# First entry of a fused attention and expert block: mask loaded ahead of the query weights, low halves behind the query split, first values behind two maxima units, more clock-keeping

## The chip, the cores and the metric

One Trainium2 chip, 8 cores, one program on all of them. Each core computes 8 of the 64 batch entries; nothing is exchanged between cores. The metric is the device time in microseconds of the slowest core: 267.04 us, median of 3 runs (266.28 to 268.15).

## The reference, cut to what matters

```python
# x (64, 256, 256), ctx (64, 120, 256), mask (64, 256, 120), all float32; mask is boolean
n  = layernorm(x)
kp, qp, vp = ctx @ Wk + bk, n @ Wq + bq, ctx @ Wv + bv     # 16 heads of 16
att = einsum(qp, kp) / sqrt(16); att = where(causal & mask, att, -1e9); att = softmax(att)
x  = x + tanh(g_xattn) * ((att @ vp) @ Wo + bo)
n2 = layernorm(x); g = n2 @ w_router; p = softmax(g); top 2 of 16 experts, 32 slots each
x  = x + tanh(g_ffn) * sum over the two of p_k * (silu(slots @ w_gate) * (slots @ w_fc)) @ w_proj
```

## The kernel before, in words

Attention runs entry by entry over b = 0 to 7, experts follow in two groups of four entries. Every engine has an instruction list written by hand (a function `step(b)` per engine, and a head of its own in front of it for entry 0), and semaphores tie the lists together. An engine never passes an instruction that waits, so the order in these lists sets what waits for what.

The head for entry 0 is what the change touches. SyncE issues the loads in one queue: x, the identity, the context, the key weights and bias, the query weights, the mask, the causal table, the query bias, the value weights and bias, then entry 1 (`load(1)`), the gates and further tables.

- TensorE: `keep_warm(8)` (8 matmuls on a tile of ones, L1144), the key projection and the transposes of the normed x (`turn_inputs(0)`, L1122 and L1137), `keep_warm(2)`, the query projection straight from the staged weights (L1451), the transposes of the keys (L1174), `keep_warm(3)`, the transposes of the queries in two halves (`turn_q(0, t)`, L1188), the value projection (L1122 again), then `step(0)`. A step begins with `maxima(b, (0, 1))`: masked scores of eight heads (L1206 and L1210), of which VectorE takes the row maxima (L739). There are eight such units per entry.
- VectorE: moments and norm of x (L697 to L707), the key bias (`bias_k`, L755) and split (L767), the query bias (`bias_q`, L774), `rows(0)` (is any key allowed, L729, and from it the scale of the queries, L731), the query split (`split_q`: L781 and four of L789), half of the keys' block layout (L796, L797), moments and norm of entry 1, the value bias (`bias_v(0)`, L762), then `step(0)`. In the split, `qcat` is the query in a high and a low part, rows_qy the projected query.
- GpSimd: the power for the norm (L358, L360), `allowed(b)` (mask times causal table, L338 to L341, in one buffer, so that entry b + 1 waits for `rows(b)` and `mask_rows(b)`), the low halves of the key and query weights (L438, L440), `mask_rows(b)` (L350, L352: the additive mask for the maxima and scores), the low half of the value weights (L445), `low_context(1)` (L365), `mask_rows(1)`, and `with_bias(0)` (L373: xb, the residual's x plus bias). Low halves are used from entry 1 on.
- ScalarE: copies and casts out of PSUM, among them the split of the keys (`split_k`, L500) and the turned maxima (L514) that all scores wait for. In `step(0)` it also issues the loads of entry 2, ahead of both: x(2) waits for `with_bias(0)`, since it overwrites x(0), and the mask of entry 2 goes behind it.

```python
def step(b):                       # ScalarE, in this order
    inputs_turned(b + 1)           # entry 0: then the shift table, L610
    load(b + 2)                    # waits xb(b); L473, L475, L480
    split_k(b + 1); heads_turned(b - 1); shifts(b); exps(b, range(2)); split_q(b + 1)
```

## Time and profile before

| what | us |
|---|---|
| median of 3 runs (range) | 267.04 (266.28 to 268.15) |
| the profiled execution | 267.55 |
| its span on the slowest core, core 3 | 265.7 |
| spans of the eight cores | 262.3, 265.3, 265.1, 265.7, 261.9, 260.3, 262.3, 258.6 |
| busy on core 3: TensorE, VectorE, ScalarE, GpSimd | 241.9 (91%), 206.8, 130.8, 97.3 |

Rows of the profile read: start in microseconds from the core's first instruction, duration, engine, line of the kernel, operation, output<-inputs, shapes, how many instructions the row merges, and in brackets the idle time of the engine ahead of it with what ended it. PE is TensorE, DVE VectorE, ACT ScalarE, POOL GpSimd; ACTq is ScalarE's queue issuing a transfer. A merged row's time runs from its first start to its last end.

### The profile page before, as it was taken

The page shows a single profiled execution, that of the slowest core. Times are in us where ns is not written, and L with a number is a line of the kernel's source. Part 1 is how long each engine was busy: PE and PEld are TensorE (multiplying, and loading weights), DVE is VectorE, ACT ScalarE, POOL GpSimd, SP SyncE. Part 2 cuts the span into 40 slices and gives each one's busy share as a digit, 9 for nine tenths or more (in the row PEclk, how much of TensorE's full clock was granted, in tenths as well). Part 3 has the DMA queues.
Part 4 walks back from the last instruction along what each step waited for, and adds up shares of the span by engine and source line. Part 5 has one row for each costly group of instructions (what it writes and reads, how often), then busy time and mean ns, then how long its engine had stood idle before and what let it go on. Part 6 is the DMA issues. An engine that isn't in the chain of part 4 may idle for free. (4 is left out here: it accounts for less than half of the span.)

```text
span 265.7 us, 5276 instructions; the slowest of 8 cores (258.6 to 265.7 us)
## 1 busy us (share of the span) xinstructions
PE 241.9 (91%) x2035; PEld 198.8 (75%) x2035; DVE 206.8 (78%) x471; ACT 130.8 (49%) x263; POOL 97.3 (37%) x143
## 2 busy tenths in 40 slices
PE   5848799989999999999998998999999898996994
PEld 1636688968988978978976986878987577972773
DVE  2298979879899899897899897655678894953755
ACT  2345185386395495485493393474243452144310
POOL 5294444045146246244244030100133088673320
PEclk9976999999999999999999999999999999999799
DMA  6871266443442533002000000000000585226235
GB/s 136 137 179 28 49 169 139 128 122 54 120 131 59 136 109 65 0 0 64 5 0 1 2 0 2 0 2 0 0 2 0 150 164 135 61 57 188 65 99 197
DMA packets 24823, 19.64 MB, mean 74 GB/s; under 512 B 4192, under 2 KB 24032, under 8 KB 24800
## 3 DMA queue, kind: packets, MB, share of 16 engines
q1 hardware_dynamic: 18896, 13.42, 20.3%
q10 hardware_dynamic: 4944, 3.28, 5.9%
q0 software_dynamic: 960, 2.62, 3.9%
q8 instruction: 16, 0.26, 0.4%
q14 instruction: 7, 0.06, 0.1%
HBM read 14.60 MB, written 4.72 MB: 73 GB/s over the span
## 5 line engine op out<-in xcount | busy, mean ns | idle before, releaser
L739 DVE TENSOR_REDUCE shiftq<-ps_max 128x4 fp32r<-128x480 f32 x64 | 39.0, 651 | 5.8 <-PE ps_max L1210 5.7
L1210 PE MATMUL ps_max<-kbd,qT 128*128 128x240 f32 x128 | 33.1, 368 | 0.0
L379 POOL TENSOR_TENSOR veps<-mv,epst 128x2 f32<-128x2 f32 x8 | 1.6, 196 | 72.9 <-DVE mv L702 72.9
L1206 PE MATMUL ps_max<-maskneg,bigident 128*128 128x480 bf16 x64 | 24.4, 382 | 2.5 <-DVE shiftq L739 2.5
L1210 PEld LDWEIGHTS ps_max<-kbd,qT 128*128 128x128 f32 x128 | 25.4, 199 | 1.3 <-issue 0.3
L1387 PE MATMUL ps_out<-wp,hid 128*32 128x256 f32 x256 | 18.6, 414 | 3.9 <-DVE kcat L964 2.0
L519 ACT ACTIVATE work<-ps_score 120x512 f32<-120x512 f32 x32 | 17.6, 612 | 6.6 <-PE ps_score L1236 6.6
L1188 PEld LDWEIGHTS ps_in<-ident_r,qcat 128*128 128x128 f32 x128 | 12.7, 145 | 9.7 <-DVE qcat L789 6.3
L532 ACT CAST qT<-ps_in 128x512 fp32r<-128x512 f32 x32 | 17.5, 605 | 2.4 <-PE ps_in L1188 2.3
L1188 PE MATMUL ps_in<-ident_r,qcat 128*128 128x128 f32 x128 | 15.0, 263 | 3.5 <-DVE qcat L789 3.3
L519 ACT ACTIVATE work<-ps_max 120x512 f32<-120x512 f32 x32 | 17.7, 625 | 0.0
L1387 PEld LDWEIGHTS ps_out<-wp,hid 128*32 128x32 f32 x256 | 8.3, 115 | 12.0 <-ACT xnT L601 2.5
L1249 PE MATMUL ps_out<-work,vext 120*32 120x256 f32 x256 | 16.9, 384 | 0.0
L1235 PE MATMUL ps_score<-qT,kbd 128*120 128x256 f32 x64 | 16.3, 288 | 0.6 <-ACT shiftT L514 0.6
L1235 PE MATMUL ps_max<-qT,kbd 128*120 128x256 f32 x64 | 16.6, 293 | 0.0
L1236 PE MATMUL ps_max<-shiftT,shift 128*120 128x256 f32 x64 | 15.9, 280 | 0.0
L1236 PE MATMUL ps_score<-shiftT,shift 128*120 128x256 f32 x64 | 15.8, 280 | 0.0
L1272 PE MATMUL ps_out<-back_rows,turn_rows 128*128 128x256 f32 x64 | 15.1, 379 | 0.0
L514 ACT CAST shiftT<-ps_max 128x256 fp32r<-128x256 f32 x16 | 5.2, 376 | 19.9 <-PE ps_max L1219 19.9
L500 ACT CAST kcat<-in_rows 120x512 fp32r<-120x512 f32 x8 | 5.0, 620 | 20.3 <-DVE in_rows L755 15.1
L789 DVE SCALAR_TENSOR_TENSOR qcat<-rows_qy,qscale,qcat 128x256 fp32r<-128x256 f32 x32 | 14.3, 506 | 0.0
L707 DVE TENSOR_SCALAR turn_rows<-xin,mv,rstd 128x256 f32<-128x256 f32 x16 | 11.7, 770 | 2.5 <-POOL rstd L360 1.2
(216 smaller groups left out, 670.4 us busy)
## 6 DMA issues: line engine op xcount, KB each, us to landing
wg<-in_L_ffn_w_gate SPq DMA_DIRECT2D x4, 512.0 KB, 5.4
wf<-in_L_ffn_w_fc SPq DMA_DIRECT2D x4, 512.0 KB, 7.2
wp<-in_L_ffn_w_proj SPq DMA_DIRECT2D x4, 512.0 KB, 8.2
xin<-in_x ACTq DMA_DIRECT2D x6, 256.0 KB, 2.9
out<-x SPq DMA_DIRECT2D x5, 256.0 KB
outputs<-staged SPq DMA_DIRECT2D x2, 512.0 KB, 4.5
out<-x ACTq DMA_DIRECT2D x3, 256.0 KB
in_rows<-in_ctx ACTq DMA_DIRECT2D x6, 120.0 KB, 3.8
```

Source lines behind the costliest of these rows:

```text
L519: nc.scalar.activation(pT[0:S2, 2 * u:2 * u + 2, :], score_banks[u % 4][0:S2, :] .rearrange("p (h t) -> p h t", h=2), ACT.Exp).then_inc(ac ...
L532: nc.scalar.copy(qT[:, 4 * f:4 * f + 4, t * P:(t + 1) * P], ps["in"][f][:, :].rearrange("p (g t) -> p g t", g=4)).then_inc(act_a.sem, 1)
L739: V.tensor_reduce(shiftq[:, s, t, quad // 2, 4 * (quad % 2):4 * (quad % 2) + 4], ps["max"][u % 2][:, 0:4 * SP2].rearrange("p (h k) -> p h ...
L789: ins = V.scalar_tensor_tensor(qcat[:, t, :, r, :], heads(qf[:, t, :]), qscale[:, b % 2, t:t + 1], qcat[:, t, :, 0, :], ALU.mult, ALU.subt ...
L1188: ins = tr(ps["in"][f][:, g * P:(g + 1) * P].bitcast(F32R), flat(qcat[:, t])[:, (4 * f + g) * P:(4 * f + g + 1) * P], ident_r[:, :])
L1206: mm(bank[:, 0:4 * SP2].rearrange("p (h k) -> p h k", h=4), bigident[:, :], maskneg[:, s, t, :].unsqueeze(1).broadcast_to([P, 4, SP2]), st ...
L1210: ins = mm(bank[:, p * 2 * SP2:(p + 1) * 2 * SP2], qT[:, g, t * P:(t + 1) * P], kbd[:, HP * g:HP * (g + 1), :].rearrange("p h k -> p (h k) ...
L1235: mm(dst, kbd[:, h, 0:S2], qT[:, u, :], start=True, stop=False)
L1236: ins = mm(dst, shift[:, h % MH, :], shiftT[:, h // MH, :], start=False, stop=True)
L1249: ins = mm(bank[32 * j:32 * (j + 1), (g % 2) * T:(g % 2 + 1) * T], vext[:, b % 2, 4 * g + j, :], pT[0:S2, 4 * g + j, :], start=True, stop= ...
L1272: ins = mm(ps["out"][1][:, t * C:(t + 1) * C], yT[:, c, t * P:(t + 1) * P], wo[:, c, :], start=c == 0, stop=c == CC - 1)
L1387: ins = mm(ps["out"][f][j * CAP:(j + 1) * CAP, (q % 2) * C:(q % 2 + 1) * C], hid[:, e, b * CAP:(b + 1) * CAP], wp[:, e, :], start=True, st ...
```

## The change

Only the work of entries 0 and 1 in the head and in `step(0)` is reordered, and eleven clock-keeping matmuls are added; no other operation is added or removed.

```diff
@@ SyncE
-            for entry, landed in KEYS + QUERIES[:1]:
+            for entry, landed in KEYS:
                 table([entry], landed)
             sp.dma_start(msk[:, 0], ...)
             table(CAUSAL, causal_in)
-            for entry, landed in QUERIES[1:] + VALUES:
+            for entry, landed in QUERIES + VALUES:
@@ GpSimd
             allowed(0)
-            gp.wait_ge(act_c.sem, act_c.upto("k_hi"))
+            mask_rows(0)
+            gp.wait_ge(act_c.sem, act_c.upto("q_hi"))
+            gp.wait_ge(dve_a.sem, dve_a.upto("qlo1", 0))
             nc.gpsimd.tensor_tensor(wkv[:, 1, :, 0:C], ...)
-            gp.wait_ge(act_c.sem, act_c.upto("q_hi"))
             nc.gpsimd.tensor_tensor(wq[:, 1], ...)
-            mask_rows(0)
-            allowed(1)
             scale_in(1)
             gp.wait_ge(act_c.sem, act_c.upto("v_hi"))
+            gp.wait_ge(dve_a.sem, dve_a.upto("xn", 1))
             nc.gpsimd.tensor_tensor(wkv[:, 1, :, C:2 * C], ...)
             low_context(1)
+            allowed(1)
             mask_rows(1)
@@ VectorE, step(b)
                 if b == 0:
-                    rows(1)
+                    bias_v(0)
                     gated_bias()
                 if cur:
                     maxima(b, (2, 3))
+                if b == 0:
+                    rows(1)
@@ VectorE, head
+            rows(0)
             bias_q(0)
-            rows(0)
             split_q(0)
...
             norm_in(1)
-            bias_v(0)
@@ TensorE, step(b)
                 maxima(b, (0, 1))
+                if b == 0:
+                    pe.wait_ge(wv_in, 16)
+                    project_first(staged_v, 1).then_inc(pe_first.sem, 1)
@@ TensorE, head
-            keep_warm(8)
+            keep_warm(13)
...
-            keep_warm(3)
+            keep_warm(9)
             for t in range(TT):
                 turn_q(0, t)
-            pe.wait_ge(wv_in, 16)
-            project_first(staged_v, 1).then_inc(pe_first.sem, 1)
```

GpSimd's order after `allowed(0)`. The sums of the prediction rest on what runs beside the query split and beside the norm of entry 1. wkv and wq are the weights' low halves, veps and rstd the norm of entry 1, back_rows the allowed keys. Before:

```order
L438 TENSOR_TENSOR wkv<-work,wkv 128x2x256 [waits act_c]
L440 TENSOR_TENSOR wq<-work,wq 128x512 [waits act_c]
L350 TENSOR_TENSOR maskneg<-back_rows,anyk 128x240 [waits dve_r]
L352 TENSOR_TENSOR shiftq<-back_rows,anyk 128x2x120 x2
L338 TENSOR_TENSOR held_gp<-epst,power 128x2 [waits gps_r,dve_r,m_in1]
L339 CAST back_rows<-msk 128x240
L341 TENSOR_TENSOR back_rows<-back_rows 128x240 [waits gps_r]
L358 TENSOR_TENSOR veps<-mv,epst 128x2 [waits dve_n]
L360 TENSOR_TENSOR rstd<-veps,power 128x2 [waits gps_a]
L445 TENSOR_TENSOR wkv<-work,wkv 128x2x256 [waits act_c]
```

After:

```order
L350 TENSOR_TENSOR maskneg<-back_rows,anyk 128x240 [waits dve_r]
L352 TENSOR_TENSOR shiftq<-back_rows,anyk 128x2x120 x2
L440 TENSOR_TENSOR wkv<-work,wkv 128x2x256 [waits dve_a,act_c]
L441 TENSOR_TENSOR wq<-work,wq 128x512
L358 TENSOR_TENSOR veps<-mv,epst 128x2 [waits dve_n]
L360 TENSOR_TENSOR rstd<-veps,power 128x2 [waits gps_a]
L445 TENSOR_TENSOR wkv<-work,wkv 128x2x256 [waits dve_a,act_c]
L365 TENSOR_TENSOR cT<-in_rows,cT 128x240 [waits act_l]
L338 TENSOR_TENSOR held_gp<-epst,power 128x2 [waits gps_r,dve_r,m_in1]
L339 CAST back_rows<-msk 128x240
```

The two low halves moved behind the mask rows and the whole query split, the third behind the norm of entry 1, and `allowed(1)` behind all of it.

VectorE's order from the norm of entry 1 (turn_rows) into `step(0)`; vext is the values with their bias, anyk and qscale belong to `rows(1)`, upper and biases are `gated_bias()`. Before:

```order
L707 TENSOR_SCALAR turn_rows<-xin,mv,rstd 128x256
L762 TENSOR_TENSOR vext<-ps_out,biases 120x16x16 [waits pe_first,bv_in]
L739 TENSOR_REDUCE shiftq<-ps_max 128x4 [waits pe_b] x2
L745 TENSOR_TENSOR xnT<-ps_in,xnT 128x512 [waits act_a]
L729 TENSOR_REDUCE anyk<-back_rows 128x2 [waits gps_r]
L731 TENSOR_SCALAR qscale<-anyk 128x2 [waits dve_r]
L992 CAST upper<-work 128x128 [waits gates_in]
L994 TENSOR_SCALAR biases<-biases,tg_x 128x256 [waits act_c]
L739 TENSOR_REDUCE shiftq<-ps_max 128x4 [waits pe_b] x2
L755 TENSOR_TENSOR in_rows<-ps_in,biases 120x256 [waits pe_a]
```

After:

```order
L708 TENSOR_SCALAR turn_rows<-xin,mv,rstd 128x256
L740 TENSOR_REDUCE shiftq<-ps_max 128x4 [waits pe_b] x2
L746 TENSOR_TENSOR xnT<-ps_in,xnT 128x512 [waits act_a]
L763 TENSOR_TENSOR vext<-ps_out,biases 120x16x16 [waits pe_first,bv_in]
L993 CAST upper<-work 128x128 [waits gates_in]
L995 TENSOR_SCALAR biases<-biases,tg_x 128x256 [waits act_c]
L740 TENSOR_REDUCE shiftq<-ps_max 128x4 [waits pe_b] x2
L730 TENSOR_REDUCE anyk<-back_rows 128x2 [waits gps_r]
L732 TENSOR_SCALAR qscale<-anyk 128x2 [waits dve_r]
L756 TENSOR_TENSOR in_rows<-ps_in,biases 120x256 [waits pe_a]
```

The value bias moved behind the first maxima, and `rows(1)` behind the second pair of maxima.

## Rows read from the trace of the kernel before

**Rows 1.** The page's second part: granted TensorE clock of core 3 in 40 slices.
```profile
PEclk9976999999999999999999999999999999999799
```
**Rows 2.** Spans and mean granted clock by core.
```profile
core 1: 265.3 us, clock 0.994
...
core 3: 265.7 us, clock 0.981
core 4: 261.9 us, clock 0.986
...
core 7: 258.6 us, clock 0.987
```
**Rows 3.** Timeline of core 4, then core 7, TensorE: the first maxima unit of entry 1.
```profile
43.44 0.38 PE L1206 MATMUL ps_max<-maskneg,bigident 128*128 128x480 bf16 x1
...
40.31 0.38 PE L1206 MATMUL ps_max<-maskneg,bigident 128*128 128x480 bf16 x1
```
**Rows 4.** Timeline of core 3, VectorE: first norm, query bias, split, norm of entry 1, `rows(1)`, gated bias.
```profile
6.25 0.74 DVE L707 TENSOR_SCALAR turn_rows<-xin,mv,rstd 128x256 f32<-128x256 f32 x2 [1.19 <-POOL rstd L360]
...
13.08 0.69 DVE L774 TENSOR_TENSOR rows_qy<-ps_in,biases 128x512 f32<-128x512 f32 x1 [0.91 <-PE ps_in L1451]
...
14.61 1.45 DVE L781 TENSOR_SCALAR qcat<-rows_qy,qscale 128x512 fp32r<-128x512 f32 x1
...
15.97 2.65 DVE L789 SCALAR_TENSOR_TENSOR qcat<-rows_qy,qscale,qcat 128x256 fp32r<-128x256 f32 x4
...
22.07 2.00 DVE L707 TENSOR_SCALAR turn_rows<-xin,mv,rstd 128x256 f32<-128x256 f32 x2 [1.14 <-issue]
...
24.44 1.21 DVE L739 TENSOR_REDUCE shiftq<-ps_max 128x4 fp32r<-128x480 f32 x2
...
26.16 0.39 DVE L729 TENSOR_REDUCE anyk<-back_rows 128x2 f32<-128x240 f32 x1
...
26.67 0.64 DVE L992 CAST upper<-work 128x128 bf16<-128x128 f32 x1
```
**Rows 5.** The same for the query split of entry 1.
```profile
36.41 0.47 DVE L781 TENSOR_SCALAR qcat<-rows_qy,qscale 128x512 fp32r<-128x512 f32 x1
...
36.80 1.66 DVE L789 SCALAR_TENSOR_TENSOR qcat<-rows_qy,qscale,qcat 128x256 fp32r<-128x256 f32 x4
```
**Rows 6.** Timeline of core 3, GpSimd.
```profile
11.56 0.66 POOL L338 TENSOR_TENSOR held_gp<-epst,power 128x2 f32<-128x2 f32 x1 [5.41 <-DMA back_rows<-c_causal]
...
14.51 1.27 POOL L440 TENSOR_TENSOR wq<-work,wq 128x512 fp32r<-128x512 f32 x1
...
21.94 1.27 POOL L445 TENSOR_TENSOR wkv<-work,wkv 128x512 fp32r<-128x512 f32 x1
...
28.32 1.29 POOL L373 TENSOR_TENSOR xb<-xin,biases 128x512 f32<-128x512 f32 x1
```
**Rows 7.** Timeline of core 3, ScalarE and its queue in `step(0)`.
```profile
29.65 0.44 ACTq L473 DMA_DIRECT2D xin<-in_x  x1
...
31.58 0.62 ACT L500 CAST kcat<-in_rows 120x512 fp32r<-120x512 f32 x1 [5.22 <-issue]
...
32.72 0.65 ACT L514 CAST shiftT<-ps_max 128x256 fp32r<-128x256 f32 x2 [0.53 <-PE ps_max L1219]
```
**Rows 8.** Timeline of core 3, TensorE: clock-keeping, key projection, query projection, clock-keeping.
```profile
0.98 3.59 PE L1144 MATMUL ps_max<-ones 128*128 128x512 bf16 x8 [0.98 <-POOL ones L426]
7.41 2.03 PE L1122 MATMUL ps_out<-work,in_rows 128*120 128x256 f32 x4 [2.84 <-DMA work<-in_L_xattn_Wk]
...
10.98 1.99 PE L1451 MATMUL ps_in<-work,x 128*128 128x256 f32 x8 [0.19 <-ACT x L495]
...
13.45 0.82 PE L1144 MATMUL ps_max<-ones 128*128 128x512 bf16 x3
```
**Rows 9.** Timeline of core 4, TensorE (query projection), then of core 1, VectorE (query bias).
```profile
11.76 3.75 PE L1451 MATMUL ps_in<-work,x 128*128 128x256 f32 x8 [1.29 <-DMA work<-in_L_xattn_Wq]
...
15.52 0.69 DVE L774 TENSOR_TENSOR rows_qy<-ps_in,biases 128x512 f32<-128x512 f32 x1 [3.73 <-DMA biases<-in_L_xattn_bq]
```

## The prediction

> **What bounds the kernel now.** I read the page's clock line first, then the cores' spans, then the timeline of the first 45 us engine by engine, since the change ends there. The clock line [rows 1] shows TensorE at its higher level (2.4 GHz) except in slices 3 and 4, about 13 to 27 us, and in one slice near the end. The spans [rows 2] with the start of entry 1 [rows 3] show what an early microsecond is worth: from there to the end core 4 takes 261.9 - 43.44 = 218.5 us and core 7 takes 258.6 - 40.31 = 218.3 us, although one begins 3.1 us after the other. So what the head gains or loses reaches the end one for one, and the time is that of the core with the worst head and tail: core 3 at 265.7, core 1 right behind at 265.3.
>
> In the head of core 3 the last wait is VectorE's, not TensorE's [rows 4]: query bias at 13.08, split 14.61 to 18.62, norm of entry 1 at 22.07 to 24.07, maxima at 24.44. From 24.44 a second chain starts, and it is the one I think the change meets: `rows(1)` ends at 26.55 [rows 4], GpSimd then writes mask rows and xb(0), done 28.32 + 1.29 = 29.61 [rows 6], ScalarE's queue issues x(2) at 29.65, and only behind its three issues come the key split (ends 32.20) and shiftT at 32.72 [rows 7], which all scores of entry 0 wait for. ScalarE could have started shiftT about 0.5 us sooner (0.53 idle in that row). Call that the slack.
>
> **The change, part by part, on core 3.**
>
> Loads. The query weights now go behind mask and causal table, so all three together land when the causal table lands now: GpSimd's wait for it ended at 11.56 [rows 6]. The projection, which began at 10.98 [rows 8], begins at about 11.55 and, at 1.99 us, lets the query bias start at 13.55: **0.47 lost**. Mask and table land earlier than now, so `rows(0)` and `mask_rows(0)` fit in VectorE's and GpSimd's idle time ahead of the query bias; I cost them at nothing. If that cover went (projection done first), `rows(0)` would cost the 0.6 us it takes now.
>
> Query split. From bias to split it is now 14.61 - 13.08 = 1.53 us, with `rows(0)` between; without it 0.69 plus a hand-over of 0.1: **0.73 gained**. The split itself takes 18.62 - 14.61 = 4.01 us [rows 4], beside GpSimd's low half of the query weights at 14.51, 1.27 us [rows 6]. The same five instructions of entry 1 take 36.80 + 1.66 - 36.41 = 2.05 us [rows 5], with none of it beside. The change leaves nothing beside it: **1.96 gained**. This is what the Trainium skill, "SBUF — State Buffer", section "Who interferes with whom", says of a VectorE instruction with two SBUF inputs against a GpSimd one that reads SBUF; by that rule, the trace agrees.
>
> Up to the norm of entry 1. From the split's end to the norm it takes 22.07 - 18.62 = 3.45 us. The two low halves now run inside it, 2 x 1.27 = 2.54 us on GpSimd ahead of the norm's power, where VectorE needs 2.31 (22.07 - 1.14 - 18.62) until its moments are done: **0.3 lost**. The norm takes 2.00 us, beside the low half of the value weights at 21.94; free of it 0.74 [rows 4]; the 1.26 between is that GpSimd instruction's 1.27 [rows 6]: **1.26 gained**.
>
> So the norm ends 0.73 + 1.96 + 1.26 - 0.47 - 0.30 = 3.2 us earlier, near 20.9, and the value bias, once ahead of the maxima, no longer holds them.
>
> From there to `rows(1)`. Today the norm's end and the end of `rows(1)`'s reduction are 26.55 - 24.07 = 2.48 us apart, with value bias, two maxima and a low half between. The change puts the gated bias (26.67 to the next maxima, 27.84: 1.17 us) and two more maxima (1.21 less overlap, 1.13) ahead of it. Also the low half of the turned x starts 1.5 us behind the norm, as now, so VectorE idles 0.3 where the value bias stood. That is 1.17 + 1.13 + 0.3 = **2.6 to 2.7 given back**. The reduction ends near 26.05, only 0.5 us earlier, and so do xb(0), the loads of entry 2 and ScalarE's key split. With the slack of 0.5, shiftT starts at most 1.0 us earlier, whatever the maxima gained. A bound for the gated bias: its cast takes 0.64 [rows 4] beside `mask_rows(1)` today, and will run beside `allowed(1)`. If free of GpSimd it might take a third; both instructions together then give 0.8 more. If fully held, nothing more. I take the held end, since GpSimd is busy there in both orders. By the same page and section a cast with SBUF input blocks against GpSimd, so that rule speaks against `allowed(1)` at this place; its price is the 0.8 just named.
>
> Clock-keeping. Five more matmuls at the start: eight took 3.59, 0.45 each at the lower level, so they end by 6.8, ahead of the key weights at 7.41 [rows 8]: nothing if the weights come no sooner, and the key projection may run at the higher level. Six more behind the keys: three took 0.82, at the higher level nine take about 2.1, ending some 2.5 us after the query bias begins, where the turned queries want TensorE at 2.1. That 0.3 is covered, since VectorE reaches the maxima 7 us after the bias. At the lower level nine take 4.0; cover still holds, barely. The queries, units and value projection behind them save at most the difference of levels, all beside VectorE's chain: nothing.
>
> **Sum.** Core 3 gains 0.5 + 0.5 less a tenth for queueing, 0.9: 264.8. Core 1's projection isn't what it waits for: the query bias waits for its own load until 15.52 [rows 9], which keeps its place in the queue. It loses nothing there, but its split stood beside less GpSimd work, so it gains about 0.3 and becomes the slowest at 265.0. The profiled execution took 267.55, 0.5 above the median and 1.85 above its span; 265.0 is 0.7 below 265.7, so from the median of 267.04 it gives **266.3 us**.
>
> **Rivals.**
>
> *The whole head gain goes through.* If the gated bias runs free, and the added early matmuls put the key projection (2.03, about 1.0 at the higher level) and the transposes behind it at the higher level, cores where x was turned late start their projection up to 1 us sooner. For it: the chain of maxima, 3 us earlier, carries most of the TensorE work. Against it: ScalarE's list stands behind xb(0). Price: 0.3 + 0.8 + 1.0 on the slowest core, up to 2.4 in all: about 264.7.
>
> *Slower: the projection waits and runs at the lower level.* On core 4 it waited 1.29 us for its weights and took 3.75 us instead of 1.99 [rows 8, 9]. The change makes every core wait longer for these weights, after TensorE idled. If the clock is at its lower level there, the query bias moves by 1.76 more. Against gains of 0.9 that is a loss of 0.9 on core 3; where the weights land another 0.5 later, or the nine matmuls at 0.45 hold the turned queries back, 1.5. It decides as soon as one slow core meets it. 268.2. For it: core 4. Against it: 13 matmuls at the start leave less idle time ahead. On this the Trainium skill, "TensorE: Matmul & The Clock Gate", section "Part 4: PE-mode transpose", says that transposes don't count as busy for the clock; of the work between key projection and query weights then only two clock-keeping matmuls would hold the level, and the sum would be this rival's.
>
> *Nothing moves.* Another core's late bias load, as core 1's, or a late mask load of entry 2 sets the end: 267.0.
>
> **How the numbers follow.** My forecast 0.53, full gain 0.17, slower 0.17, nothing 0.13. 1% (2.7 us) is about what this measurement can tell from no change. Forecast and "nothing" lie inside it. The full gain crosses it only if every slow core takes all of it, 0.12 with what the forecast's upper bound adds; slower crosses it only if 1.76 meets a weight load over a microsecond late, 0.04. Range: from 264.5, the full gain's value, to 268.3, the slower rival's with its own bound; the tails beyond hold under 0.2.
>
> **What would show it.** Right: on core 3 the split (L782 and L790) in about 2.1 us, the norm of entry 1 in 0.74, the first maxima near 21; and `rows(1)`'s reduction ending near 26, key split and shiftT no more than 1 us earlier than 32.72, with VectorE and TensorE idle ahead of them. Wrong: a query projection of 3 us or more; shiftT earlier by over 1.5 us, which would drop the hand-over at xb(0); the split still at 3 us beside an idle GpSimd; from the first maxima unit of entry 1 to the end other than 218.4 us on undisturbed cores.

## The result, and the profile after

| | before | changed |
|---|---|---|
| median of 20 runs, us (lowest to highest) | 267.65 (266.06 to 270.89) | 266.74 (263.48 to 271.80) |
| ratio, 95% interval | | 0.9941 (0.9915 to 0.9967) |
| profiled execution, us | 267.55 | 266.52 |

Executions in which the cores of a die ran disturbed are left out of this ratio and of every ratio and mean span below, so it isn't that of the medians. It makes 1.6 us gained (0.9 to 2.3): less than the 1% that the prediction named as what this measurement can tell, yet more than nothing, and more than the 0.7 us forecast. The page after is of core 1, that of before of core 3: TensorE's busy time is the same (242.1 against 241.9), VectorE's 202.3 against 206.8, and in the clock line, against [rows 1], slice 4 is no longer at 6, slice 5 now stands at 7, and the dip near the end is gone.

```profile
PE 242.1 (91%) x2046; PEld 198.7 (75%) x2046; DVE 202.3 (76%) x471; ACT 130.8 (49%) x263; POOL 96.6 (36%) x143
...
PEclk9979799999999999999999999999999999999999
```

Spans by core, to be held against [rows 2]:

```profile
core 1: 264.7 us, clock 0.987
...
core 3: 261.8 us, clock 0.992
core 4: 258.0 us, clock 0.998
...
core 7: 262.4 us, clock 0.993
```

Core 3 fell from 265.7 to 261.8 and core 1, as forecast, is now the slowest, but core 7 rose from 258.6 to 262.4. The first maxima unit of entry 1, on TensorE of core 1 and then of core 4, answers to [rows 3]:

```profile
42.71 0.38 PE L1208 MATMUL ps_max<-maskneg,bigident 128*128 128x480 bf16 x1
```
```profile
39.52 0.38 PE L1208 MATMUL ps_max<-maskneg,bigident 128*128 128x480 bf16 x1
```

On core 4 the rest takes 258.0 - 39.52 = 218.5 us, as before; on cores 4 to 7 it is 217.8 to 219.6 (218.3 to 218.5 before). On cores 0 to 3, the slowest core among them, it is 220.6 to 223.0 (221.5 to 223.9 before) and doesn't repeat: core 3's is 0.8 us shorter, and nothing on record ties that to the change. What the change reorders lies ahead of that unit. I describe it for every core by the start of the query bias and by distances from there: to shiftT, to that unit, and two on the way. The middle core's distances stand in the table, core 3's in brackets.

| us | before | changed |
|---|---|---|
| query bias starts, mean of 8 cores | 14.36 | 14.36 |
| the same, earliest and latest core | 12.51, 16.36 | 12.17, 17.86 |
| bias to the end of the norm of entry 1 | 9.75 (core 3: 10.99) | 7.57 (7.84) |
| bias to the end of `rows(1)`'s reduction | 12.24 (13.47) | 11.91 (12.18) |
| bias to shiftT | 18.40 (19.64) | 16.98 (17.23) |
| bias to first maxima unit of entry 1 | 27.57 (28.82) | 26.13 (26.39) |

From the query bias to shiftT five cores gained 1.4 us, cores 4 and 7 gained 1.7 and core 3 gained 2.4. Core 3 had been the worst, as there alone GpSimd's low half of the query weights (14.51, [rows 6]) stood beside the first step of the split, which took 1.45 [rows 4]. On the other seven cores the mask rows stood beside it and it took 0.71 to 0.77; core 0 before:

```profile
14.42 0.71 DVE L781 TENSOR_SCALAR qcat<-rows_qy,qscale 128x512 fp32r<-128x512 f32 x1
```

Ahead of the query bias nothing was gained in the mean, and the spread grew.

VectorE of core 1, to be read against [rows 4] (columns as there):

```profile
16.57 0.69 DVE L775 TENSOR_TENSOR rows_qy<-ps_in,biases 128x512 f32<-128x512 f32 x1 [3.21 <-PE ps_in L1456]
17.37 0.49 DVE L782 TENSOR_SCALAR qcat<-rows_qy,qscale 128x512 fp32r<-128x512 f32 x1
18.05 1.67 DVE L790 SCALAR_TENSOR_TENSOR qcat<-rows_qy,qscale,qcat 128x256 fp32r<-128x256 f32 x4 [0.20 <-ACT qcat L508]
...
23.41 0.74 DVE L708 TENSOR_SCALAR turn_rows<-xin,mv,rstd 128x256 f32<-128x256 f32 x2 [1.38 <-issue]
...
26.51 0.26 DVE L993 CAST upper<-work 128x128 bf16<-128x128 f32 x1
26.69 0.34 DVE L995 TENSOR_SCALAR biases<-biases,tg_x 128x256 f32<-128x256 f32 x1
26.95 1.21 DVE L740 TENSOR_REDUCE shiftq<-ps_max 128x4 fp32r<-128x480 f32 x2
28.09 0.38 DVE L730 TENSOR_REDUCE anyk<-back_rows 128x2 f32<-128x240 f32 x1
```

Against core 3 before, the first step of the split takes 0.49 instead of 1.45 and its four others 1.67 instead of 2.65, the norm 0.74 instead of 2.00, and the gated bias' cast 0.26 instead of 0.64. GpSimd of the same core, against [rows 6]: the low halves stand behind the split and the norm, and xb(0) ends at 31.48.

```profile
19.86 1.29 POOL L440 TENSOR_TENSOR wkv<-work,wkv 128x512 fp32r<-128x512 f32 x1 [4.96 <-DVE qcat L790]
...
24.29 1.27 POOL L445 TENSOR_TENSOR wkv<-work,wkv 128x512 fp32r<-128x512 f32 x1 [0.97 <-DVE turn_rows L708]
...
30.18 1.30 POOL L373 TENSOR_TENSOR xb<-xin,biases 128x512 f32<-128x512 f32 x1
```

ScalarE of the same core, against [rows 7]:

```profile
31.52 0.44 ACTq L474 DMA_DIRECT2D xin<-in_x  x1
32.00 0.47 ACTq L476 DMA_DIRECT2D msk<-in_mask_BxSxS_bf  x1
32.51 0.48 ACTq L481 DMA_DIRECT2D in_rows<-in_ctx  x1
33.03 0.62 ACT L501 CAST kcat<-in_rows 120x512 fp32r<-120x512 f32 x1 [6.60 <-issue]
33.55 0.64 ACT L515 CAST shiftT<-ps_max 128x256 fp32r<-128x256 f32 x2
```

shiftT no longer has idle time ahead of it: it stands right behind the key split, which stands behind the three issues, which stand behind xb(0). Before, 0.53 of idle time stood there, ended by TensorE's turned maxima. The wait that ends last has changed hands.

TensorE of core 3, against [rows 8], then of core 1, then of core 7:

```profile
6.28 1.10 PE L1124 MATMUL ps_out<-work,in_rows 128*120 128x256 f32 x4 [0.39 <-DMA work<-in_L_xattn_Wk]
...
9.84 1.97 PE L1456 MATMUL ps_in<-work,x 128*128 128x256 f32 x8 [1.59 <-DMA work<-in_L_xattn_Wq]
```
```profile
12.94 3.52 PE L1456 MATMUL ps_in<-work,x 128*128 128x256 f32 x8 [3.64 <-DMA work<-in_L_xattn_Wq]
```
```profile
14.35 3.40 PE L1456 MATMUL ps_in<-work,x 128*128 128x256 f32 x8 [4.91 <-DMA work<-in_L_xattn_Wq]
```

The key projection takes 1.1 on seven cores, where it took 2.03 on five: thirteen clock-keeping matmuls leave only 0.4 to 2.2 us idle ahead of it, where eight left 2.2 to 3.1. That this is the clock's higher level is read from the durations alone: the granted clock reads 1.00 there both before (core 3, 7.4 to 9.4 us) and after (6.2 to 7.4). But all eight cores now wait for the query weights, where two of eight did before. Where they land early the projection takes 1.97; on cores 1, 2 and 7 they land at 12.94, 12.62 and 14.35, and it takes 3.52, 3.75 and 3.40; on core 1 the granted clock is 0.50 from 14 to 16 us. In the mean of the eight cores the projection begins at 11.50 instead of 11.17 and takes 2.56 instead of 2.92, and the two cancel.

### The profile page after: what moved, and what is told of

Same layout as the page of the kernel before. It is cut to its first block and busy times, and to the rows that moved or that the text cites. A ratio compares the mean times of both kernels' runs of the same rounds, so it can differ in the third digit from the quotient of the medians.

```text
span 264.7 us, 5300 instructions; the slowest of 8 cores (257.6 to 264.7 us)
## 1 busy us (share of the span) xinstructions
PE 242.1 (91%) x2046; PEld 198.7 (75%) x2046; DVE 202.3 (76%) x471; ACT 130.8 (49%) x263; POOL 96.6 (36%) x143
## 2 busy tenths in 40 slices
DMA packets 24823, 19.64 MB, mean 74 GB/s; under 512 B 4192, under 2 KB 24032, under 8 KB 24800
## 5 line engine op out<-in xcount | busy, mean ns | idle before, releaser
L1212 PE MATMUL ps_max<-kbd,qT 128*128 128x240 f32 x128 | 32.5, 363 | 0.0
L1212 PEld LDWEIGHTS ps_max<-kbd,qT 128*128 128x128 f32 x128 | 25.1, 196 | 0.9
L1389 PE MATMUL ps_out<-wp,hid 128*32 128x256 f32 x256 | 16.7, 383 | 3.9 <-DVE kcat L965 2.0
L1190 PEld LDWEIGHTS ps_in<-ident_r,qcat 128*128 128x128 f32 x128 | 12.1, 140 | 6.5 <-DVE qcat L790 3.4
L1238 PE MATMUL ps_score<-shiftT,shift 128*120 128x256 f32 x64 | 15.8, 281 | 0.0
L1389 PEld LDWEIGHTS ps_out<-wp,hid 128*32 128x32 f32 x256 | 7.4, 109 | 10.5 <-ACT xnT L602 2.4
L1190 PE MATMUL ps_in<-ident_r,qcat 128*128 128x128 f32 x128 | 14.3, 253 | 0.4 <-ACT qT L533 0.4
L790 DVE SCALAR_TENSOR_TENSOR qcat<-rows_qy,qscale,qcat 128x256 fp32r<-128x256 f32 x32 | 13.3, 474 | 0.2 <-ACT qcat L508 0.2
L1163 PE MATMUL ps_in<-wq,xnT 128*128 128x256 f32 x84 | 13.1, 291 | 0.0
```

The costliest lines, as they stand in the source:

```text
L1190: ins = tr(ps["in"][f][:, g * P:(g + 1) * P].bitcast(F32R), flat(qcat[:, t])[:, (4 * f + g) * P:(4 * f + g + 1) * P], ident_r[:, :])
L1212: ins = mm(bank[:, p * 2 * SP2:(p + 1) * 2 * SP2], qT[:, g, t * P:(t + 1) * P], kbd[:, HP * g:HP * (g + 1), :].rearrange("p h k -> p (h k) ...
L1238: ins = mm(dst, shift[:, h % MH, :], shiftT[:, h // MH, :], start=False, stop=True)
L1389: ins = mm(ps["out"][f][j * CAP:(j + 1) * CAP, (q % 2) * C:(q % 2 + 1) * C], hid[:, e, b * CAP:(b + 1) * CAP], wp[:, e, :], start=True, st ...
```

## The experiments

Distances are those of the table above, from one profiled execution each and on most cores; cores that stand apart are named where it matters. A ratio is against the kernel before, five rounds each. The last column is the span averaged over the eight cores and over the executions (4 to 12 of each kernel), less the same mean of the kernel before on the same chip: it doesn't hang on one late core, as the whole time does. Line numbers shift by a few where lines were added.

| kernel | ratio (95%) | bias starts: mean, latest | to shiftT | to maxima unit | mean span against before, us (95%) |
|---|---|---|---|---|---|
| changed, 20 runs | 0.9941 (0.9915 to 0.9967) | 14.36, 17.86 | 16.98 | 26.14 on 7 | |
| changed, once more | 0.9923 (0.9860 to 0.9987) | 12.96, 16.88 | 16.99 | 26.14 on 4 cores, 27.3 on 3 | -2.1 (± 0.5) |
| e1: loads as before | 0.9894 (0.9839 to 0.9950) | 13.15, 15.93 | 17.05 | 26.2 on 3, 27.3 and more on 5 | -2.2 (± 1.1) |
| e2: clock-keeping as before | 0.9952 (0.9916 to 0.9988) | 13.88, 14.99 | 16.97 | 26.13 on 5, 27.2 and more on 3 | -0.8 (± 0.4) |
| e3: GpSimd as before | 0.9962 (0.9911 to 1.0014) | 14.70, 17.58 | 18.1 to 18.9 | 27.3 to 29.0 | -0.4 (± 1.0) |
| e4: entry 2's loads on SyncE | 0.9889 (0.9836 to 0.9942) | 13.82, 16.45 | 15.79 | 24.96 on 6 | -2.6 (± 0.3) |
| e6: e4 and e1 | 0.9938 (0.9892 to 0.9983) | 13.24, 16.40 | 15.9 | 25.0 on 6 | -2.8 (± 0.6) |
| e12: e6 once more | 0.9897 (0.9853 to 0.9941) | 13.55, 15.98 | 15.9 | 25.1 on 6 | -3.1 (± 0.4) |
| e7: e6, two matmuls before the scores | 0.9881 (0.9841 to 0.9922) | 12.76, 16.76 | 15.9 | 25.45 on 6 | -3.1 (± 0.3) |
| e8: e1, five matmuls before the scores | 0.9923 (0.9871 to 0.9975) | 12.22, 13.62 | 17.05 | 26.2 on 6 | -2.6 (± 0.6) |
| e10: before, entry 2's loads on SyncE | 0.9983 (0.9935 to 1.0032) | 13.66, 16.24 | 18.4 to 20.0 | 27.6 to 29.1 | -0.4 (± 0.7) |
| e11: order alone | 0.9987 (0.9939 to 1.0035) | 14.02, 16.02 | 17.00 on 6 | 26.16 on 6 | -0.9 (± 1.0) |

An interval of half a per cent either way is 1.3 us, and one core's late weights move the time by as much. So the ratios don't separate neighbours in this table. The distances do, since they repeat within 0.1 us on the cores whose clock stays up, and the mean spans tell apart the larger steps.

**e1: the query weights ahead of mask and causal table again.**

```diff
-            for entry, landed in KEYS:
+            for entry, landed in KEYS + QUERIES[:1]:
...
-            for entry, landed in QUERIES + VALUES:
+            for entry, landed in QUERIES[1:] + VALUES:
```

> The changed kernel with one part undone: the query weights are loaded ahead of mask and causal table again. Theory (the weights' landing sets the start of the query bias, and every later event keeps its distance to it): on each core the query projection starts about 1 us sooner where it waited for its weights, unless the later mask now holds rows(0), which comes ahead of the query bias; the distance from the query bias to the turned maxima's cast (shiftT) stays at 17.0 us. Fewer cores project at the lower clock level. Ratio to the kernel before 0.990 to 0.993, so 0 to 0.4% under the changed kernel's 0.994. Rival (load order is worth nothing, projection and mask balance out): ratio 0.994, start of the query bias as in the changed kernel. Rival (the mask is worth more): rows(0) waits and the query bias starts up to 1 us later, ratio 0.996 or more.

Six of eight projections took 1.96 to 1.99, one 2.37, and only core 6, whose weights landed at 12.25, took 3.57. The ratio is the better one, 0.9894 against 0.9941, with intervals that overlap, and the mean span is that of the changed kernel (-2.2 against -2.1). The distance to shiftT is unchanged on seven cores (on core 2, whose clock had fallen between 18 and 22 us, it is 17.76), so nothing behind the query bias needed the mask and table early. What came unasked is in the distance to the maxima unit: on five cores the scores of entry 0 ran slowly. Windows of core 0 (columns: length, busy time of TensorE and of its weight load, VectorE, ScalarE, GpSimd, granted clock, DMA share, GB/s), then its first scores on TensorE, then the same place on core 3:

```profile
26.00:28.00 2.00, 1.17 (x10) 0.89 (x8) 1.41 (x3) 0.00 (x0) 1.21 (x1) 1.00 0.00 0
28.00:30.00 2.00, 1.03 (x10) 0.83 (x8) 0.61 (x1) 1.16 (x3) 0.00 (x0) 0.94 0.69 156
30.00:32.00 2.00, 2.00 (x9) 2.00 (x10) 0.68 (x2) 0.60 (x1) 1.18 (x4) 0.50 0.58 56
```
```profile
29.96 0.57 PE L1237 MATMUL ps_score<-qT,kbd 128*120 128x256 f32 x1 [0.97 <-ACT shiftT L515]
...
30.53 0.41 PE L1237 MATMUL ps_score<-qT,kbd 128*120 128x256 f32 x1
```
```profile
29.40 0.38 PE L1237 MATMUL ps_score<-qT,kbd 128*120 128x256 f32 x1 [1.01 <-ACT shiftT L515]
...
29.74 0.28 PE L1237 MATMUL ps_score<-qT,kbd 128*120 128x256 f32 x1
```

TensorE idles about 1 us for shiftT on both; the clock falls to half on core 0 at that moment and the scores take 0.41 instead of 0.28, while core 3 keeps 1.00. The price is 27.33 - 26.23 = 1.1 us to the maxima unit. In the changed kernel's own repeat (e9) three cores show the same 27.3; core 5's granted clock is 0.75 and 0.50 in the windows 34 to 36 and 36 to 38 us, right behind its shiftT.

**e2: eight and three clock-keeping matmuls, as before.** Diff: `keep_warm(13)` to `keep_warm(8)`, `keep_warm(9)` to `keep_warm(3)`.

> The changed kernel with one part undone: 8 and 3 clock-keeping matmuls as before instead of 13 and 9. Theory (VectorE's chain hides TensorE behind the query bias, but the projection ahead of it does not hide): key projection back to 2.0 us and query projection at 2.9 us or more on more cores, so the query bias starts 0.5 to 1.5 us later on them; from the query bias to shiftT still 17.0 us although the turned queries, the first two units and the value projection run at the lower level; ratio about 0.997. Rival (clock-keeping behind the keys is what brought the gain): the distance from query bias to shiftT grows by 0.5 us or more. Rival (nothing): ratio 0.994.

The key projection took 1.98 to 2.03 on five cores again, and the projection of the queries 1.96 to 3.75. shiftT stands at 16.97 to 16.99 on seven cores, as with the nine: the six matmuls behind the keys give and cost nothing on the way to it. The ratio can't be told from that of the changed kernel. The mean span can: 0.8 us gained (0.4 either way) where the changed kernel gains 2.1 (0.5). e11 against e1 takes the same matmuls away under the old load order and says the same, 0.9 against 2.2, each with 1.0 or 1.1 either way. So the added matmuls are worth about 1.3 us (0.6) on the mean core, more than half of what the change gained, with late query weights too. Where they earn it isn't shown: in the single profiles entry 1's first unit begins at 40.53 on the mean core here and at 40.53 and 39.86 in the two of the changed kernel.

**e3: GpSimd in the order of before** (low halves ahead of the mask rows, `allowed(1)` early, no wait for the split or the norm).

```diff
             allowed(0)
-            mask_rows(0)
-            gp.wait_ge(act_c.sem, act_c.upto("q_hi"))
-            gp.wait_ge(dve_a.sem, dve_a.upto("qlo1", 0))
+            gp.wait_ge(act_c.sem, act_c.upto("k_hi"))
             nc.gpsimd.tensor_tensor(wkv[:, 1, :, 0:C], ...)
+            gp.wait_ge(act_c.sem, act_c.upto("q_hi"))
             nc.gpsimd.tensor_tensor(wq[:, 1], ...)
+            mask_rows(0)
+            allowed(1)
             scale_in(1)
             gp.wait_ge(act_c.sem, act_c.upto("v_hi"))
-            gp.wait_ge(dve_a.sem, dve_a.upto("xn", 1))
             nc.gpsimd.tensor_tensor(wkv[:, 1, :, C:2 * C], ...)
             low_context(1)
-            allowed(1)
```

> The changed kernel with one part undone: GpSimd's order as before (low halves of key and query weights ahead of the mask rows, allowed(1) ahead of the norm's power, low half of the value weights right behind it). Theory (VectorE's query split and norm of entry 1 are held by GpSimd instructions beside them): the split's four steps take 2.2 us or more again instead of 1.67, the norm 2.0 us instead of 0.74, gated bias back to 0.6 each only where GpSimd stands beside it; the query bias to shiftT distance grows from 17.0 by 1.5 to 2.5 us; ratio 1.000 to 1.004. Rival (the order of rows(1) and the value bias brought the gain, not the contention): distance grows by less than 0.7 us, ratio under 0.997.

The distance to shiftT is 1.1 to 2.0 us longer on all eight cores. VectorE, then GpSimd, of core 0:

```profile
15.41 0.79 DVE L781 TENSOR_SCALAR qcat<-rows_qy,qscale 128x512 fp32r<-128x512 f32 x1
16.12 2.65 DVE L789 SCALAR_TENSOR_TENSOR qcat<-rows_qy,qscale,qcat 128x256 fp32r<-128x256 f32 x4
...
22.22 1.98 DVE L707 TENSOR_SCALAR turn_rows<-xin,mv,rstd 128x256 f32<-128x256 f32 x2 [1.14 <-issue]
```
```profile
16.61 1.48 POOL L352 TENSOR_TENSOR shiftq<-back_rows,anyk 128x240 fp32r<-128x240 f32 x2
...
22.09 1.26 POOL L445 TENSOR_TENSOR wkv<-work,wkv 128x512 fp32r<-128x512 f32 x1
```

With GpSimd beside them the same instructions take 0.79, 2.65 and 1.98 instead of 0.49, 1.67 and 0.74. That is 2.5 us in sum; at the end of the norm 1.2 to 2.0 us of it is left (2.00 on core 0, 9.57 against 7.57), and 1.1 to 2.0 arrives at shiftT. In the mean of the cores shiftT then stands 18.54 behind the query bias, against 17.02 in the changed kernel and 18.62 before: the whole gain behind the bias is gone. GpSimd's order is its cause, shown by taking it away. The mean span agrees, 0.4 gained (1.0 either way) instead of 2.1. That share, 1.7, and the clock-keeping's 1.3 are each read by leaving one out; they come to more than 2.1, and how they overlap isn't shown. The ratio of 0.9962 missed the 1.000 to 1.004 expected and can't be told from the changed kernel's, as the clock-keeping and whatever else lies ahead of the bias stayed in place.

**e4: x, mask and context of entry 2 issued by SyncE instead of ScalarE**, the rest as changed.

```diff
@@ SyncE, ahead of the expert weights
+            sp.wait_ge(gps_x.sem, gps_x.upto("xb", 0))
+            sp.dma_start(xin[:, 0], ...).then_inc(x_in[0], 16)
+            sp.wait_ge(gps_r.sem, gps_r.upto("cast", 0))
+            sp.dma_start(msk[:, 0], ...).then_inc(m_in[0], 16)
+            sp.wait_ge(pe_first.sem, pe_first.upto("v"))
+            sp.dma_start(cin[:, 0], ...).then_inc(c_in[0], 16)
@@ ScalarE, step(b)
-                if b + 2 < B:
+                if b and b + 2 < B:
```

> The changed kernel with the three loads of entry 2 issued by SyncE instead of ScalarE, waits unchanged, so that ScalarE goes straight to the key split and the turned maxima. Theory (in the changed kernel the cast shiftT stands behind these loads on ScalarE in every core, the idle time ended by issue): shiftT starts 0.4 to 0.5 us behind VectorE's last maxima: 1.2 us sooner on cores whose maxima run at the higher clock level, 0.2 us sooner on the others, and the maxima of entry 1 follow by the same, unless the mask of entry 2 holds them; ratio 0.990 to 0.993. Rival (another wait is just behind, the allowed keys of entry 2 or SyncE's expert loads): shiftT sooner, but the first maxima unit of entry 1 no sooner relative to the query bias than 26.1 us; ratio 0.994.

The distance to shiftT fell from 16.98 to between 15.78 and 15.80, on all eight cores. ScalarE, then VectorE of core 0, whose SyncE issues x(2) at 28.31:

```profile
25.83 0.62 ACT L504 CAST kcat<-in_rows 120x512 fp32r<-120x512 f32 x1 [2.62 <-DVE in_rows L759]
29.14 0.65 ACT L518 CAST shiftT<-ps_max 128x256 fp32r<-128x256 f32 x2 [2.69 <-PE ps_max L1224]
```
```profile
27.46 1.22 DVE L743 TENSOR_REDUCE shiftq<-ps_max 128x4 fp32r<-128x480 f32 x2 [0.20 <-PE ps_max L1215]
```

The key split is over 2.69 us before shiftT, and shiftT follows the last maxima by 29.14 - 28.68 = 0.46, as it did before the change. So in the changed kernel 1.2 us of what VectorE had gained waited behind three issues that shiftT has nothing to do with, on six cores; on cores 1 and 2, where the clock fell to 0.5 to 0.6 between 26 and 30 us and the last maxima ended 1.0 us later, it was 0.2. The mean span shows less of it than the distances: 0.4 better than the changed kernel's, 0.6 either way.

**e10: the same edit on the kernel before.**

> The kernel before with the loads of entry 2 issued by SyncE, nothing else altered. Theory (before the change VectorE's last maxima held shiftT, not ScalarE's queue, which was 0 to 0.5 us from it; only the change made ScalarE the last wait): from query bias to shiftT 18.2 to 18.5 us instead of 18.4 to 18.6, ratio 0.998 to 1.001. Rival (ScalarE's queue cost the kernel before as much as the changed one): 17.2 us and ratio 0.995.

Ratio 0.9983. From the end of `rows(1)`'s reduction to shiftT it takes 6.16 to 6.17, exactly as in the kernel before; in the changed kernel it is 5.07 and in e4 3.87. There the maxima ended last, so freeing ScalarE gives nothing: it has become the bound by the change. (The distance from the bias scatters more than the 18.2 to 18.5 expected; that comes from ahead of that reduction.)

**e6 and e12: e4 with the loads of e1, run twice; e7: that and two matmuls of clock-keeping ahead of the scores.** The diff of e7 over e6, in TensorE's `step(b)`:

```diff
+                if b == 0:
+                    keep_warm(2, ps["out"][0])
                 scores(b, range(8))
```

> Both edits that helped, on the changed kernel: query weights loaded ahead of mask and table again, and the loads of entry 2 issued by SyncE. Theory (they act at different places, the first on when the query bias starts, the second on the distance from it to shiftT): the query bias starts near 13 us on most cores as in the first alone, shiftT 15.8 us behind it, the first maxima unit of entry 1 25.0 behind it on all cores, since TensorE no longer idles 1 to 2 us ahead of the scores and its clock does not fall there; ratio 0.984 to 0.987. Rival (both relieve the same wait, or a later mask of entry 2 now holds): ratio 0.989 as with either alone.

> The kernel with the old load order and SyncE's loads of entry 2 once more, since its first ratio of 0.994 (interval 0.989 to 0.998) does not go with its trace, in which every distance is the shortest of all kernels: theory, 15.8 us to shiftT and 25.0 to the maxima unit, ratio 0.986 to 0.990, as the first was raised by cores whose query weights landed late. Rival (something behind the head takes it back): ratio 0.994 again.

> The kernel with both edits, and two clock-keeping matmuls on a free bank between the last query projection of entry 1 and the scores of entry 0. Theory (the level falls only where TensorE idled longer): 0.1% either way of the kernel with both edits alone; where that one still shows distances of 26 us from query bias to the first maxima unit of entry 1, they are 25.0 here. Rival (TensorE's own chain is full there): 0.2 us longer on every core.

The distances of e4 stay under the load order of e1: 15.8 to 15.9 to shiftT, 25.0 to 25.1 to the maxima unit on six cores each time. All eight had been expected; where the clock fell on the way it was up to 27.4 (core 2 of e12). The whole time gave 0.9938 once, against an expected 0.984 to 0.987, and 0.9897 the other time, which says how little one ratio settles here; the mean spans, -2.8 and -3.1, agree. In e7 the unit comes 0.4 later than in e6 at the same shiftT, twice what the rival had: TensorE has no idle time left there, and its two matmuls stand in the way. TensorE of e7's core 0, right behind the last query projection; shiftT starts at 27.45:

```profile
28.20 0.60 PE L1149 MATMUL ps_out<-ones 128*128 128x512 bf16 x2
28.45 0.47 PE L1240 MATMUL ps_score<-qT,kbd 128*120 128x256 f32 x1
```

Still e7 has the lowest ratio of all, 0.9881, and its mean span is that of e12. So what these two matmuls cost doesn't show in the time, and e7 can't be told from e1, e4 or e12.

**e8: e1 with five such matmuls ahead of the scores**, where TensorE does idle.

> The changed kernel with the old load order and five clock-keeping matmuls on a free bank between the last query projection of entry 1 and the scores of entry 0; ScalarE still issues the loads of entry 2. Theory (on five of eight cores of the kernel with the old load order alone, the scores ran at the lower clock level after TensorE had waited for shiftT, and the first maxima unit of entry 1 came 27.3 us behind the query bias, against 26.2 on the others): with the wait filled all eight cores show 26.2, and the ratio falls from 0.989 to 0.986. Rival (what slows the scores is not the clock): five or so cores still at 27.3.

TensorE of core 0:

```profile
28.42 1.25 PE L1146 MATMUL ps_out<-ones 128*128 128x512 bf16 x5
29.58 0.38 PE L1237 MATMUL ps_score<-qT,kbd 128*120 128x256 f32 x1
```

On six cores the filled wait costs nothing, and they reach the maxima unit at 26.14 to 26.33, where e1 had three. From 26 to 46 us the granted clock stays at 1.00 on all eight. But cores 4 and 5 stood at 27.0, not at the 26.2 expected. There the clock had been at 0.50 between 22 and 24 us, the last maxima ended 0.9 later than on the others, TensorE had no wait left to fill, and the five matmuls stood in the way: on core 4 they ran from 28.82 on, shiftT began at 28.29, and the scores only at 29.72.

```profile
29.72 0.47 PE L1237 MATMUL ps_score<-qT,kbd 128*120 128x256 f32 x1
```

In the changed kernel core 1's maxima ended as late, and its unit came at 26.14. The ratio, 0.9923 against an expected fall to 0.986, shows no gain against e1's 0.9894, and the mean spans, -2.6 and -2.2, don't separate the two.

**e9: the changed kernel once more, and e11: the order of the engines' lists alone**, with the loads and the clock-keeping of before.

> The changed kernel once more, unaltered, beside the three others on the same chip: ratio 0.994 by the first timing. Theory: from query bias to shiftT 17.0 us on every core, and query projections of 3 us and more on those cores whose query weights land last, which are then the slowest of their die. Rival (the first profile was a stray): other distances, or slow projections on early cores.

> The changed kernel with the load order and the clock-keeping as before: only the order on GpSimd, VectorE and TensorE is changed. Theory (the order gives 1.4 us from query bias to the first maxima unit of entry 1 by itself, and the load order and the clock-keeping change only when the query bias starts): 17.0 us from query bias to shiftT, 26.1 to the maxima unit on cores whose scores run at the higher level and 27.3 on others; query projections of 3 us on most cores and key projections of 2.0; rows(0) waits for the mask where the projection is early; ratio 0.993 to 0.996. Rival (the order needs the clock-keeping behind the keys, as the turned queries and the first units would run at the lower level): 17.5 us or more to shiftT.

In e9 cores 5 and 6 got their query weights at 12.95 and 13.46 and took 3.75 and 3.32, and they, with core 3, are the slowest of the chip. In another profile it was cores 1, 2 and 7. So which core is late isn't a property of the core. The distance of 17.0 to shiftT came on seven cores, not on every one as expected: on core 3 the clock fell between 20 and 24 us and again between 30 and 34, and shiftT stood at 18.22, the maxima unit at 28.58.

In e11 the distances of the changed kernel appear on most cores (16.98 to 17.03 to shiftT on six), so the order alone makes them. Its ratio of 0.9987 still is no gain, and missed the 0.993 to 0.996 expected; its mean span is 0.9 better than before, with 1.0 either way. In its profile the slowest core, core 0, started its bias at 16.02, and not for the weights: its projection ended at 14.03, and `rows(0)` waited for GpSimd, whose causal table landed at 14.18, behind the query weights in the queue.

```profile
15.51 0.40 DVE L730 TENSOR_REDUCE anyk<-back_rows 128x2 f32<-128x240 f32 x1 [3.80 <-POOL back_rows L341]
```

From there core 0 took 28.18, 2.0 more than the others. 0.9 of that lies ahead of `rows(1)`'s reduction, where the clock was at 0.50 from 18 to 24 us, and the rest where it fell once more:

```profile
34.00:36.00 2.00, 1.41 (x6) 1.41 (x7) 1.29 (x2) 0.70 (x3) 0.68 (x3) 0.61 0.47 82
```

16.02 + 28.18 + 221.4 gives its span of 265.6. Whether that explains the ratio over five rounds isn't shown; the interval reaches down to 0.9939.

**The loads, over all profiles.** With thirteen early matmuls the mean start of the query bias is 13.15, 13.24, 12.76, 12.22 and 13.55 in the five profiles with the load order of before, mean 12.98, and 14.36, 12.96, 14.70 and 13.82 in the four with the changed order, mean 13.96. The latest core stands at 15.7 and 17.2 in the mean. That points to a cost of 1.0 to 1.5 us for the changed order, but it isn't firm: on the chip of e6 to e9 it is 12.74 against 12.96, and in the mean spans the old order is worth 0.1 (1.1 either way) between e1 and the changed kernel and 0.3 to 0.6 (0.5 to 0.7) between e6 or e12 and e4. The old order has a price as well, in the mask of e11's core 0 above. With eight early matmuls the start is 14.36, 13.66 and 14.02 under the old order and 13.88 under the changed one (e2). So thirteen go with a start about 1 us earlier under the old order, and with none that shows under the changed one.

## Why the prediction was right, and where its steps were not

The number came out right (266.3 forecast, 266.74 measured), and the main mechanism behind the query bias was the forecast one: GpSimd's instructions out of VectorE's way, part of the gain lost at ScalarE's list. That the number is so close is partly luck. The kernel before moved from 267.04 us on three runs to 267.65 on twenty, and the gain was 1.6 us (0.9 to 2.3), over twice the 0.7 forecast. One sign named for being wrong came true, shiftT earlier by over 1.5 us: on core 3 it started at 29.65 instead of 32.72, 3.1 us earlier where the forecast had at most 1.0. Another came true on cores 1, 2 and 7, a query projection of 3 us or more. Core 3's rows: entry 1's moments, `rows(1)`, shiftT.

```profile
17.35 0.75 DVE L698 BATCH_NORM_STATS2 stat<-xin 128x6 f32<-128x256 f32 x2 [0.54 <-DMA xin<-in_x]
...
24.21 0.39 DVE L730 TENSOR_REDUCE anyk<-back_rows 128x2 f32<-128x240 f32 x1
```
```profile
29.65 0.64 ACT L515 CAST shiftT<-ps_max 128x256 fp32r<-128x256 f32 x2
```

Of the 3.1 us, 0.7 lies ahead of the query bias (12.42 instead of 13.08) and 2.4 behind it. By the prediction's terms the latter would have been 0.73 + 1.96 - 0.30 + 1.26 - 2.65 + 0.5 = 1.5. Measured on core 3 they are 0.74 + 1.65 - 0.51 + 1.27 - 1.86 + 1.10 = 2.4.

- **One for one to the end: right on one die.** From the maxima unit to the end it is 217.5 to 219.6 on one die (221.1 once, on core 0 of e3). On the other, where the slowest core mostly is, it is 220.0 to 224.0, whatever the start: that scatter is larger than all that the change gained, and its cause stays open. The prediction had read the one die only.
- **Bias to split, 0.73: right** on core 3; on the other cores 1.23 to 1.43 had stood there before, and less was gained.
- **Split, 2.05, and norm, 0.74: right in mechanism.** On core 1 the split took 18.05 + 1.67 - 17.37 = 2.35, with 0.20 of it a wait for ScalarE that I had not counted. Shown by e3, which brings 2.65 and 1.98 back. But the 1.96 gained was core 3's alone; on the other cores the split had taken about 3.1.
- **Low halves ahead of the norm, 0.3 lost: 0.24** on core 1; on core 3 0.51, by a wait of 0.54 for entry 1's x that wasn't forecast.
- **Loads, 0.47 lost on core 3: the step failed.** I took one core's landing for the rule. The weights landed at 9.84 on core 3 and at 14.35 on core 7, and core 3's query bias started 0.66 earlier, not 0.47 later. What the order costs lies in the spread, on a different core each time; its size isn't firm (0 to 1 us on the mean core, by the section above).
- **Clock-keeping, costed at nothing: wrong.** It cut the key projection from 2.03 to 1.1 and the transposes behind it from 1.06 to 0.60. At the query bias the later weights cancel that in this profile (14.36 in both means), but by the mean spans of e2 and e11 the eleven matmuls are worth about 1.3 us. This is the largest term that the sum left out.
- **Gated bias, 1.17: mis-sized.** It took 26.95 - 26.51 = 0.44. I had taken the held end of the bound; but it ran beside `allowed(1)` (its cast at 26.31, its product at 26.77) and was hardly held by it. With nothing of GpSimd beside them, in e3, the two took 0.22 and 0.35. The Trainium skill's rule had been read as speaking against `allowed(1)` at this place. That one of the two is held did show, but it was GpSimd, and by little: its product took 0.82 to 0.83 on all eight cores, and 0.70 to 0.71 in entry 2, where no VectorE instruction stood beside it. Below are its second instruction before and GpSimd's rows after. Instead of 2.6 to 2.7, 28.47 - 24.15 - 2.48 = 1.84 was given back.

```profile
27.23 0.69 DVE L994 TENSOR_SCALAR biases<-biases,tg_x 128x256 f32<-128x256 f32 x1
```
```profile
26.31 0.38 POOL L339 CAST back_rows<-msk 128x240 f32<-128x240 uint8 x1
26.77 0.82 POOL L341 TENSOR_TENSOR back_rows<-back_rows 128x240 f32<-128x240 f32 x1
```

- **Hand-over to ScalarE: right in kind, mis-sized.** The key split does stand right ahead of shiftT. From the reduction's end to shiftT I had 6.17 - 0.5 = 5.67; it took 5.07. 0.43 of those 0.60 is the issue of the mask load, which took 0.47 (at 32.00 in ScalarE's rows) where core 3 took 0.90 before, below, and the other cores up to 1.44. Why it was shorter stays open. e4 and e10 show both halves: in the changed kernel ScalarE's list costs 1.2 on the cores whose maxima weren't slowed, in the one before nothing.

```profile
30.12 0.90 ACTq L475 DMA_DIRECT2D msk<-in_mask_BxSxS_bf  x1
```

- **Core 1, "gains about 0.3": right by luck.** Its first maxima unit of entry 1 came 0.35 earlier, 42.71 instead of 43.06, out of two terms that the prediction didn't have: 1.4 gained behind the bias, and 16.57 - 15.52 = 1.05 lost ahead of it, by its query weights and the 3.52 of its projection. It became the slowest for another reason than the one I gave, which was the load of the query bias.
- **The slower rival** (projection waits and runs at the lower level, +1.76) did happen, on cores 1, 2 and 7 of this profile and 5 and 6 of e9: 1.4 to 1.8 us each. It didn't decide the sign, as the 1.4 gained on every core and the clock-keeping stood against it. Its point of decision was right, and its chance of 0.17 came from core 4 alone; core 6 before shows the same, 3.75 after a wait of 1.96.
- **The rival of the whole gain** had both its conditions met, a gated bias nearly free and key projection and transposes at the shorter durations, on seven cores. It had priced them at up to 2.4 us, and the 1.6 measured lies between that and the forecast's 0.7.
- **The level at the projection.** With weights that came 1.05 to 1.70 us after TensorE was ready (cores 0, 3, 4, 5 and 6) it stayed at the higher level, with 3.64 and 4.91 (cores 1 and 7) it did not; core 2 had only 0.95, but behind 2.24 ahead of its keys, and its transposes already took 1.06 instead of 0.60. Among such waits it goes either way: in e4 cores 2 and 3 waited 3.23 and 3.08 and took 3.75, core 1 waited 3.21 and took 1.97, with the granted clock at 1.00:

```profile
12.18 1.97 PE L1459 MATMUL ps_in<-work,x 128*128 128x256 f32 x8 [3.21 <-DMA work<-in_L_xattn_Wq]
```

  By the Trainium skill, "TensorE: Matmul & The Clock Gate", "Part 4: PE-mode transpose", transposes don't count as busy, and the rival had let the level be lost on every core; on five of the eight it wasn't. No run here separates the transposes from the idle time beside them, so how they count stays open.

Where did VectorE's gain go, forecast as 3.2 us with the loads' 0.47 taken off, 3.7 without? On core 3 it was 10.99 - 7.84 = 3.15 to the norm. On most cores it was 2.18 (9.75 - 7.57); 1.84 was given back at `rows(1)`, and 6.17 - 5.07 = 1.10 came again behind it: 2.18 - 1.84 + 1.10 = 1.44, the 1.4 measured. The 1.10 came because the two maxima and the gated bias that went ahead of `rows(1)` no longer stand behind it: the last maxima of entry 0 end 32.86 - 28.47 = 4.39 after its reduction, and before it was shiftT's 6.17 less 0.46. From 4.39 + 0.46 to 5.07 is what ScalarE's list still holds on core 1; on cores whose maxima weren't slowed it is 1.2.

## What to carry to other kernels

When an engine's chain gets shorter, look at once at the in-order list that ends second: transfers with a wait of their own, issued from a compute engine, hold everything behind them, and move them to an idle queue (e4: shiftT 1.2 us sooner on most cores). A load moved behind others must be costed over all cores, by the latest landing, not by that of the core that is slowest today. Clock-keeping matmuls may be worth more than the stretch they stand in shows (1.3 us here), and they cost where there is no wait to fill (e7, cores 4 and 5 of e8). If a few tenths of a per cent are at stake, compare distances between two events on every core, and spans averaged over the cores: the first repeat to 0.1 us where the clock stays up, the second showed the clock-keeping's share, which the ratios hid.

## What the runs showed of the hardware that I had not expected

- The same load lands at very different times on the eight cores: the query projection began between 9.84 and 14.35 in one execution of the changed kernel, and the order of the cores changes from profile to profile.
- Idle time of about 1 us ahead of the scores, at the end of 4 us in which TensorE was busy 1.17 + 1.03, went with a fall of the granted clock of e1's core 0 from 1.00 to 0.50. Core 3 had 1.17 + 0.99 and kept 1.00. Five of eight cores lost 1.1 us and more this way in that execution. With five matmuls in the gap none of the eight fell there (e8).
- VectorE's casts and scalings with one tensor input contend with GpSimd as well, and it isn't always VectorE that waits. Beside the low halves and mask rows the first step of the split took 0.71 to 1.45 before, against 0.49 free, the norm 2.00 against 0.74, the gated bias 0.64 and 0.69 against 0.22 and 0.35 (e3). Beside `allowed(1)` the gated bias took 0.26 and 0.34, and GpSimd's product there 0.82 instead of 0.7. The Trainium skill, "SBUF — State Buffer", "Who interferes with whom", says that casts and tensor_scalar can enter a mode with the port pair shared with GpSimd, and then one of the two blocks; the trace agrees, by these rows.
